# Ternary weights by two comparisons, a new order of the first half, and one joint load of value half and down weights

## The chip, the cores and the metric

One Trainium2 chip (trn2), all 8 NeuronCores, one program on each. The batch of 16 sequences is split: each core has 2 sequences of 128 tokens with 128 features, and holds all weights. The cores don't talk to each other. The metric is the device time in microseconds of the slowest core; the kernel's figure is the median of three runs. The engines of a core are TensorE (PE; PEld is its weight load), VectorE (DVE), ScalarE (ACT), GpSimd (POOL) and SyncE (SP), which here only issues transfers.

## What is computed

Four blocks, one after the other, on `x` of 16 x 128 x 128, all in fp32:

```
# L0: gated feed-forward with quantised activations and ternary down weights
scale = cond @ norm_w.T + 1
h = x * scale * rsqrt(mean(x*x) + 1e-6)
val, gate = split(h @ up_w.T)                 # 128 -> 2 x 512
h = val * gelu(gate)
s = 127 / max(max|h|, 1e-5);  hq = clip(round(h*s), -128, 127) / s
m = max(mean|down_w|, 1e-5);  wq = clip(round(down_w/m), -1, 1) * m
x = hq @ wq.T + x
# L1: transformer block, 16 heads of 8; six modulation rows from the condition
t = silu(cond @ W_t1.T + b_t1) @ W_t2.T + b_t2
g1,b1,g2,b2,a1,a2 = split(silu(t + c_embd) @ W_c.T + b_c)
x = x + a1 * (attention(layernorm(x)*g1 + b1) @ W_o.T + b_o)
x = x + a2 * (gelu_tanh((layernorm(x)*g2 + b2) @ W_f1.T + b_f1) @ W_f2.T + b_f2)
# L2: layernorm, weight, bias and tanh(cond @ lin_w.T + lin_b)
# L3: adapter with weights made from the condition
Wd_b = Wd + 0.1*(cond @ Wdd.T + bdd);  Wu_b likewise from Wdu, bdu
x = x + relu(x @ Wd_b + bd) @ Wu_b + bu
```

The layernorms use an epsilon of 1e-5.

## The kernel before

Everything is written out by hand: five instruction streams, one per engine, each in a fixed order, tied by semaphores (`s["..."]`). An engine runs its stream in order, so an instruction that waits holds everything behind it. `b` is the sequence (0 or 1), and almost each step is a small function of `b`; the order in which the functions are called at the end of each engine's block is the schedule. Each sequence has four PSUM banks (`BA`, `BB`, `BC`, `BD`); `cb` is bank `BD` of sequence 1, used for the small products from the condition and for the adapter's made weights.

**Loads (L207 to L217).** SP issues `small`, the gate half of the up weights, the value half, the down weights (256 KB each, rows of 2 KB), `wb` (W_t2, W_c and the q, k, v weights, 640 KB), four parts of the adapter's condition weights (`wdd`, `wdu`, 4 MB in all), `wc` and `wa`. ScalarE's queue issues `x`, `cpk` (vectors) and `rows` (bias rows).

**L0.** TensorE turns `x`, multiplies by the gate half (`up(b, 1)`, L354) and the value half (`up(b, 0)`). ScalarE applies Gelu (L643), VectorE makes `hid` (L808), its largest magnitude `amax` (L814), the step `s127` (L820), its inverse (L825), the output scale `osc` (L826), and `hq`, rounded by adding 1536 in fp16 (L829). TensorE turns `hq` (L387), ScalarE takes it to SBUF as `hqT` (L648), and L394 multiplies by the ternary down weights.
The ternary weights come so: ScalarE sums |w| (L654), a matmul with ones spreads the total (L369), VectorE makes mean and inverse (L836, L840), ScalarE scales the weights and adds a large constant that rounds (L666), VectorE clips (L848) and subtracts the constant, into fp16 (L851). `first_residual` (L874) makes `x1`.

**Condition.** L362 and L379 are the first and second product, each followed by bias, a tanh on ScalarE and two small steps of the silu on Pool; L555 makes the four modulation columns (`cvec`, L967), `gates(b)` (L404) the two gate rows, both into `cb`, each copied by ScalarE (L742). L373 spreads four bias rows over all partitions, copied as `rowb` (L674). Pool's `gate_rows(b)` (L279 to L291) makes gate rows and biases from them, and then the residual with bias `x1b`.

**Norms.** For each norm and sequence: `bn_stats` (L857), `bn_aggr` (L861), the variance plus epsilon (`ve`, L863), a power of -0.5 on Pool (L266), the normalised `xn` (L868), a turn on TensorE (L422), scale and bias on ScalarE.

**Attention.** q, k, v (L435, L437) after their bias rows (L428, L430). q and k are split into three bf16 parts (`first_parts` on ScalarE, `split_rest`, `second_split`, `third_split` on VectorE, copies of parts by `duplicate` on Pool and ScalarE), turned (`turned_stacks`, L450), and multiplied to scores, maxima, probabilities and values. Between these stand the adapter's matmuls (L415), whose first group waits for both copies of the gate rows, as they use the same bank.

**Order before, of what the change touches.** TensorE: `up(0,1)`, `up(0,0)`, L362, `up(1,1)`, L369, `up(1,0)`, L373, L379, warm matmul, turn of `hq(0)`, two warm matmuls, ternary product 0, L555, bias rows 0, two warm, turn of `xn(0)`, bias rows 1, projections 0, turn of `hq(1)`, gates 0, ternary product 1, gates 1, adapter, stacks 0. A warm matmul (`busy`, L332) writes a bank that nobody reads. The chains behind the projections, for both sequences, are not reordered.

Of the kernel before, what the change touches and what calls it, by code (L numbers as in the profile page):

```python
# [25 lines left out]
S = B // CORES  # L26
# [24 lines left out]
ROUND32 = 12582912.0  # L51
# [10 lines left out]
W_T2, W_C, W_QKV, NWB = 0, D, 7 * D, 10 * D  # L62
# [5 lines left out]
def build_program(nc, t_in, out):  # L68
    ctx = ExitStack()
    with ctx:  # L70
        def sb(name, shape, dt=F32):
# [21 lines left out]
        wup = sb("wup", [P, 2 * FF])  # L93
        wdown = sb("wdown", [P, FF])
        down_q = sb("down_q", [P, FF])
        down_c = sb("down_c", [P, FF])
        down16 = sb("down16", [P, NF, D], F16)
        wmean = sb("wmean", [P, 3])
# [45 lines left out]
        st = sb("st", [P, 3, S, 6])  # L144
        mv = sb("mv", [P, 3, S, 2])
        ve = sb("ve", [P, 3, S])
# [24 lines left out]
        names = """ld_cpk ld_small ld_x xT_done ld_gate ld_val ld_down ld_wb ld_rows ld_wc ld_wa  # L171
            ld_wdd1 ld_wdd2 ld_wdu1 ld_wdu2 out_written
            const_ready rows_zero spread_done rowb_ready ones_ready ident_ready ident16_ready pads_ready ones_pad_ready hl_zero hl_ready
# [3 lines left out]
            dsum_ready dtot_done wmean_ready wround_ready down16_ready   # L177
            dw_done turns_ready base_part base_ready wd_own wu_own w_ready
            u_done gate_ready hid_ready amax_ready s127_ready qs_ready osc_ready hq_ready hqTp_done hqT_ready y_done
            x1_ready x1b_ready st1_ready mv1_ready ve1_ready rstd1_ready xn1_ready xn1T_done h1T_ready  # L180
            qk_done v_done v_ready split_part split_ready dup_ready dup2_ready stackT_done qkT0_ready qkT1_ready
            s_done max_ready max_part mparts_ready maxTp_done maxT_ready st_done probs_ready
            pv_part den_done pv_done rden_ready oT_ready x2_done x2b_ready st2_ready mv2_ready ve2_ready rstd2_ready
            xn2_ready xn2T_done h2T_ready f1_done g2_ready x3_done st3_ready mv3_ready ve3_ready rstd3_ready
# [45 lines left out]
        def _(pool):  # L230
# [32 lines left out]
            def root(n, b):  # L263
                k = n + 1
                pool.wait_ge(s[f"ve{k}_ready"], b + 1)
                pool.tensor_tensor(rstd[:, n, b:b + 1], ve[:, n, b:b + 1], neghalf[:, 0:1], ALU.pow  # L266
                                   ).then_inc(s[f"rstd{k}_ready"], 1)
# [11 lines left out]
            def gate_rows(b):  # L279

                pool.wait_ge(s["rowb_ready"], 1)
                pool.wait_ge(s["araw_ready"], b + 1)
                pool.tensor_tensor(a_row[:, b].rearrange("p a d -> p (a d)"), a_raw[:, b, :],
                                   row(R_BA, 2 * D), ALU.add).then_inc(s["arow_ready"], 1)
                pool.wait_ge(s["arow_ready"], b + 1)
                pool.tensor_tensor(bias_o[:, b, :], row(R_BO), a_row[:, b, 0, :], ALU.mult).then_inc(s["bias_ready"], 1)
                pool.tensor_tensor(bias_f[:, b, :], row(R_BF2), a_row[:, b, 1, :], ALU.mult
                                   ).then_inc(s["bias_ready"], 1)
                pool.wait_ge(s["x1_ready"], b + 1)
                pool.wait_ge(s["bias_ready"], 2 * b + 1)  # L290
# [5 lines left out]
            duplicate(1)  # L296
            gate_rows(0)
            gate_rows(1)
# [29 lines left out]
        def _(pe):  # L328
# [22 lines left out]
            def up(b, j):  # L351
                pe.wait_ge(s["hT_ready"], b + 1)
                pe.wait_ge(s[("ld_val", "ld_gate")[j]], 16)
                pe.matmul(bank(b, j, FF), hT[:, b, :], wup[:, j * FF:(j + 1) * FF], start=True, stop=True  # L354
                          ).then_inc(s["u_done"], 1)
# [5 lines left out]
            for n, c0 in enumerate((S_T1, S_LIN)):  # L361
# [413 lines left out]
        def _(dve):  # L775
# [22 lines left out]
            for q in range(GD):  # L798
# [3 lines left out]
                if q >= GD - 2:  # L802
                    h.then_inc(s["hl_ready"], 1)
# [273 lines left out]
```

## Time and profile before

| | us |
|---|---|
| three runs | 54.53, 54.96, 55.21 (median 54.96) |
| profiled execution, its own time | 54.3 |
| its span on the slowest core (core 3) | 52.1 (all cores: 51.7 to 52.1) |
| busy in it: PE, PEld, DVE, ACT, POOL | 42.6, 27.8, 31.2, 25.5, 21.0 |

Times in rows are microseconds from the span's start, unless marked ns. A row of the timeline has the start, the time from the first start to the last end of a merged group, engine, line, operation, what it writes and reads, and in brackets how long the engine was idle before and what ended that. A PE row is the time to the end of a pipelined matmul; the next may start before. The chain of waits follows the last instruction back to what released each step, and gives only the share of each that nothing else covers.

### The profile page before, as it was taken

What the parts mean: (1) busy time and instruction counts of PE and PEld (TensorE: products, weight loads), DVE (VectorE), ACT (ScalarE), POOL (GpSimd) and SP (SyncE); (2) the same over time, 40 slices, a digit from 0 to 9 for tenths busy, and PEclk for the clock granted to TensorE, in tenths of its full rate; (3) what the DMA queues carried; (4) which work ended last, traced back from release to release, by engine and by line L of the source; (5) the groups of instructions that cost most, each with busy time, mean ns of one, the idle gap of its engine ahead of it and who ended that gap; (6) DMA issues with size and microseconds to landing.
All of it is one profiled execution on the core that took longest, in us unless ns stands there. A gap on an engine that the chain in (4) does not pass through costs nothing.

```text
span 52.1 us, 1252 instructions; the slowest of 8 cores (51.7 to 52.1 us)
## 1 busy us (share of the span) xinstructions
PE 42.6 (82%) x475; PEld 27.8 (53%) x475; DVE 31.2 (60%) x89; ACT 25.5 (49%) x58; POOL 21.0 (40%) x47
## 2 busy tenths in 40 slices
PE   4998849998899976998956895499998999996900
PEld 2333226543958643655616395276784979752800
DVE  2996505847996068077999879786297434541220
ACT  0194057566953368057630769009963656353200
POOL 4956880203040020400399999984040591240000
PEclk9999999999999999999999999999999999999998
DMA  0797979998999999994120001100000000000011
GB/s 0 166 183 212 232 235 363 318 315 296 321 333 384 308 333 350 320 303 173 41 72 0 0 13 50 50 0 13 0 0 0 0 0 0 0 13 0 0 50 50
DMA packets 2648, 7.16 MB, mean 137 GB/s; under 512 B 433, under 2 KB 1361, under 8 KB 2130
## 3 DMA queue, kind: packets, MB, share of 16 engines
q1 hardware_dynamic: 2352, 6.93, 43.8%
q10 hardware_dynamic: 290, 0.14, 1.2%
q8 instruction: 4, 0.07, 0.5%
q14 instruction: 2, 0.02, 0.2%
HBM read 6.68 MB, written 0.13 MB: 131 GB/s over the span
## 4 chain that ended last, share of the span: by engine, by line
PE 43%; DVE 21%; DMA 10%; issue 9%; ACT 7%; SPq 2%; POOLq 1%; POOL 1%; DVEq 0%; ACTq 0%
DMA wup<-valT_dram 10%; PE banks L354 6%; PE banks L502 5%; PE banks L415 5%; DVE nmax L909 5%; PE banks L422 3%; PE banks L435 2%; PE banks L519 2%; DVE mparts L919 2%; ACT probs L721 2%; PE banks L450 2%; DVE stack L898 2%; PE banks L530 2%; PE banks L373 2%; PE banks L510 2%
## 5 line engine op out<-in xcount | busy, mean ns | idle before, releaser
L266 POOL TENSOR_TENSOR rstd<-ve,neghalf 128x1 f32<-128x1 f32 x6 | 3.3, 553 | 10.8 <-DVE ve L863 10.8
L909 DVE TENSOR_REDUCE nmax<-banks 128x8 f32<-128x1024 f32 (+1 forms) x5 | 4.9, 1005 | 1.0 <-PE banks L470 1.0
L721 ACT ACTIVATE probs<-banks 128x1024 f32<-128x1024 f32 x4 | 3.9, 1021 | 2.9 <-PE banks L489 2.9
L354 PE MATMUL banks<-wup,hT 128*128 128x512 f32 x8 | 4.4, 634 | 1.1 <-DMA wup<-valT_dram 0.7
L332 PE MATMUL banks<-sel,identb 128*128 128x512 bf16 x13 | 3.9, 379 | 0.0
L716 ACT COPY qkT<-banks 128x1024 bf16<-128x1024 bf16 x2 | 2.0, 1012 | 3.6 <-PE banks L450 3.6
L276 POOL COPY stack<-stack 128x128 f32<-128x128 f32 x2 | 0.6, 290 | 7.6 <-ACT stack L699 7.6
L337 PE MATMUL banks<-const-bfloat16-1.0 128*128 128x512 bf16 x6 | 2.7, 623 | 0.8 <-PEq L1069 0.8
L502 PE MATMUL banks<-probs,ones_pad 128*32 128x128 f32 x64 | 2.6, 278 | 0.6 <-ACT probs L721 0.5
L450 PE MATMUL banks<-identb,stack 128*128 128x128 bf16 x32 | 2.1, 219 | 1.1 <-DVE stack L898 1.1
L727 ACT ACTIVATE g2T<-banks,cpk 128x128 f32<-128x128 f32 x8 | 2.3, 368 | 1.2 <-PE banks L519 1.2
L450 PEld LDWEIGHTS banks<-identb,stack 128*128 128x128 bf16 x32 | 1.8, 98 | 2.0 <-issue 2.0
L857 DVE BATCH_NORM_STATS2 st<-banks 128x6 f32<-128x128 f32 x4 | 1.2, 299 | 2.7 <-PE banks L514 1.4
L808 DVE SCALAR_TENSOR_TENSOR hid<-banks,rinv,gate 128x512 f32<-128x512 f32 x2 | 1.5, 746 | 2.2 <-PE banks L354 2.2
L868 DVE TENSOR_SCALAR xn<-banks,mv,rstd 128x128 f32<-128x128 f32 x4 | 1.5, 386 | 2.0 <-POOL rstd L266 2.0
L643 ACT ACTIVATE gate<-banks,rinv 128x512 f32<-128x512 f32 x2 | 1.4, 687 | 2.6 <-PE banks L354 2.6
L415 PE MATMUL banks<-wdd,hl 128*32 128x256 f32 x32 | 2.1, 384 | 0.5 <-issue 0.5
L305 POOL TENSOR_TENSOR wf_s<-wc,a_row 128x512 f32<-128x512 f32 x2 | 2.5, 1272 | 0.0
L634 ACT ACT_TABLE_LOAD x1 | 1.3, 1283 | 2.4 <-DVE rows L776 2.4
L354 PEld LDWEIGHTS banks<-wup,hT 128*128 128x128 f32 x8 | 1.2, 189 | 2.3 <-issue 1.5
L519 PE MATMUL banks<-h2T,wc 128*128 128x128 f32 x16 | 2.2, 281 | 0.2 <-ACT h2T L680 0.2
L502 PE MATMUL banks<-probs,v_pad 128*32 128x128 f32 x64 | 2.3, 274 | 0.0
(152 smaller groups left out, 115.9 us busy)
## 6 DMA issues: line engine op xcount, KB each, us to landing
wdd<-wdd_dram SPq DMA_DIRECT2D x2, 1024.0 KB, 11.8
wdu<-wdu_dram SPq DMA_DIRECT2D x2, 1024.0 KB, 17.0
wb<-wb_dram SPq DMA_DIRECT2D x1, 640.0 KB, 7.4
wc<-wc_dram SPq DMA_DIRECT2D x1, 576.0 KB, 18.9
wup<-gateT_dram SPq DMA_DIRECT2D x1, 256.0 KB, 4.1
wup<-valT_dram SPq DMA_DIRECT2D x1, 256.0 KB, 5.4
wdown<-downT_dram SPq DMA_DIRECT2D x1, 256.0 KB, 5.9
wa<-wa_dram SPq DMA_DIRECT2D x1, 256.0 KB, 19.9
```

Of the source, the lines that this page charges most:

```text
L266: pool.tensor_tensor(rstd[:, n, b:b + 1], ve[:, n, b:b + 1], neghalf[:, 0:1], ALU.pow).then_inc(s[f"rstd{k}_ready"], 1)
L305: pool.tensor_tensor(wf2_s[:, b, :, :], wc[:, W_F2:W_F2 + FF].rearrange("p (c d) -> p c d", d=D), a_row[:, b, 1, :].unsqueeze(1).broadcast ...
L332: pe.matmul(bank(b, i, NC * P), identb[:, :], sel[:, :, :].rearrange("p c k -> p (c k)"), start=True, stop=True)
L337: pe.matmul(bank(0, BD, NC * P), one[:, 0:P], one, start=True, stop=True)
L354: pe.matmul(bank(b, j, FF), hT[:, b, :], wup[:, j * FF:(j + 1) * FF], start=True, stop=True).then_inc(s["u_done"], 1)
L415: mm = pe.matmul(cb[j * STRIP:(j + 1) * STRIP, n * S * D:(n + 1) * S * D], hl[:, o:o + STRIP], w[:, i, j, :], start=(i == 0), stop=(i == G ...
L450: mm = pe.transpose(t[:, (w * NC + c) * P:(w * NC + c + 1) * P], stack[:, b, w, hf, JU * c:JU * (c + 1), :].rearrange("p h r -> p (h r)"), ...
L502: mm = pe.matmul(pb[b][c * STRIP:(c + 1) * STRIP, (BA, BB)[den], 0:P], w, probs[:, b, hf, j, c * P:(c + 1) * P], start=(slot == 0), stop=( ...
L519: pe.matmul(hidden_bank(b, c), wc[:, W_F1 + c * D:W_F1 + (c + 1) * D], h2T[:, b, :], start=True, stop=True).then_inc(s["f1_done"], 1)
L721: act.activation(probs[:, b, hf, :, :], pb[b][:, JU * hf:JU * (hf + 1), :], ACT.Exp, scale=SM_SCALE).then_inc(s["probs_ready"], 1)
L727: act.activation(g2T[:, b, c, :], hidden_bank(b, c), ACT.Gelu_apprx_tanh, bias=vec(V_BF1 + c)).then_inc(s["g2_ready"], 1)
L909: dve.tensor_reduce(nmax[:, b, lo:hi], pb[b][:, lo:hi, :].rearrange("p j (c k) -> p j c k", k=P), AX_X, ALU.max, negate=True).then_inc(s[" ...
```

## The change

1. The value half and the down weights are one tensor (`valdownT`, 128 rows of 4 KB) and one transfer into `vald`; the gate half has its own tile. W_t2 leaves `wb` and comes by a transfer of its own behind them. `up(b, 0)` and the sum of |w| wait for the joint transfer.
2. The ternary weights are `(w < -m/2) - (w > m/2)`, that is, with the sign turned, by two comparisons on VectorE; the output scale uses -m. ScalarE's scaling and two VectorE passes go. The total goes to bank `BC` of sequence 1 and doesn't wait for `tanb`.
3. VectorE quantises `hq(0)` before it touches the total; `osc` is made after the ternary weights. `hidden(1)`, `largest(1)` and what follows move behind `xn(0)`. The four `hl` products move from before `hidden(0)` to behind the first aggregate.
4. TensorE: `up(1,0)` moves behind the ternary product 0; L373 behind the gate products; `gates(1)` and `gates(0)` follow projections 0, into two banks, with no copy between; the turn of `hq(1)`, bias rows 1 and ternary product 1 come after them. Fewer warm matmuls stand before L555 and more before the ternary product.
5. ScalarE follows: `hqT(0)` before the tanh of `z2`; `hqT(1)` and `rowb` after the gate copies and before `duplicate(0)`.
6. The epsilon is put into the statistics as a third group with zero count, so `bn_aggr` gives the variance with epsilon; `ve` goes, and Pool takes the root from `mv`. Two small memsets at the start prepare that.
7. Pool makes the rows of both sequences, then both `x1b`.

The diff, cut to its core:

```diff
-            sp.dma_start(wup[:, FF:2 * FF], t_in["gateT"]).then_inc(s["ld_gate"], 16)
-            sp.dma_start(wup[:, 0:FF], t_in["valT"]).then_inc(s["ld_val"], 16)
-            sp.dma_start(wdown[:, :], t_in["downT"]).then_inc(s["ld_down"], 16)
+            sp.dma_start(wgate[:, :], t_in["gateT"]).then_inc(s["ld_gate"], 16)
+            sp.dma_start(vald[:, :], t_in["valdownT"]).then_inc(s["ld_vald"], 16)
+            sp.dma_start(wt2[:, :], t_in["wt2"]).then_inc(s["ld_wt2"], 16)
             sp.dma_start(wb[:, :], t_in["wb"]).then_inc(s["ld_wb"], 16)
...
@@ gpsimd @@
+            gate_rows(1)
             gate_rows(0)
-            gate_rows(1)
+            residual_bias(0)
+            residual_bias(1)
...
@@ tensor @@
             pe.wait_ge(s["dsum_ready"], 1)
-            pe.wait_ge(s["tanb_ready"], 1)
-            pe.matmul(cb[:, 0:1], ones[:, :], wmean[:, 0:1], start=True, stop=True).then_inc(s["dtot_done"], 1)
-            up(1, 0)
-            pe.wait_ge(s["ld_rows"], 16)
-            pe.matmul(bank(0, BD, 4 * D), ident[:, 0:1].broadcast_to([P, P]), rows[:, R_BA:R_BA + 4 * D],
-                      start=True, stop=True).then_inc(s["spread_done"], 1)
-            pe.wait_ge(s["ld_wb"], 16)
-            pe.wait_ge(s["s1_ready"], 1)
-            pe.wait_ge(s["wmean_ready"], 1)
-            pe.matmul(cb[:, 0:S], wb[:, W_T2:W_T2 + D], z1[:, 3, :], start=True, stop=True
-                      ).then_inc(s["vec2_done"], 1)
+            pe.matmul(bank(1, BC, 1), ones[:, :], wmean[:, WM_SUM:WM_SUM + 1], start=True, stop=True
+                      ).then_inc(s["dtot_done"], 1)
...
             def gates(b):
-                if b:
-                    pe.wait_ge(s["araw_ready"], b)
-                else:
-                    pe.wait_ge(s["cvec_ready"], 1)
-                pe.matmul(cb[:, 0:2 * D], z2[:, 3, b:b + 1].broadcast_to([P, P]), wb[:, W_C + 4 * D:W_C + 6 * D],
+                pe.wait_ge(s["cvec_ready"], 1)
+                pe.matmul(bank(1, (BD, BC)[b], 2 * D), z2[:, 3, b:b + 1].broadcast_to([P, P]), wb[:, W_C + 4 * D:W_C + 6 * D],
...
-            busy(1, 1, BC)
+            busy(2, 0, BD)
             turned_hidden(0)
-            busy(2, 1, BC)
+            busy(1, 0, BD)
+            pe.wait_ge(s["ld_wt2"], 16)
+            pe.wait_ge(s["s1_ready"], 1)
+            pe.wait_ge(s["tanb_ready"], 1)
+            pe.matmul(cb[:, 0:S], wt2[:, :], z1[:, 3, :], start=True, stop=True).then_inc(s["vec2_done"], 1)
+            busy(2, 0, BD)
             ternary_down(0)
+            up(1, 0)
+            pe.wait_ge(s["ld_wb"], 16)
             pe.wait_ge(s["s2_ready"], 1)
...
             mm.then_inc(s["cvec_done"], 1)
+            busy(1, 0, BD)
+            turned_norm(0, 0, BC, "xn1_ready", "xn1T_done")
             projections_bias(0)
-            busy(2, 1, BC)
-            turned_norm(0, 0, BC, "xn1_ready", "xn1T_done")
+            busy(1, 0, BD)
+            projections(0)
+            gates(1)
+            gates(0)
+            pe.matmul(bank(0, BD, 4 * D), ident[:, 0:1].broadcast_to([P, P]), rows[:, R_BA:R_BA + 4 * D],
+                      start=True, stop=True).then_inc(s["spread_done"], 1)
+            pe.wait_ge(s["araw_ready"], 1)
+            turned_hidden(1)
             projections_bias(1)
-            projections(0)
-            turned_hidden(1)
-            gates(0)
             ternary_down(1)
-            gates(1)
...
@@ scalar @@
-            act.activation(down_q[:, :], wdown[:, :], ACT.Copy, bias=ROUND32, scale=wmean[:, 2:3]
-                           ).then_inc(s["wround_ready"], 1)
+            turned_hidden(0)
             act.wait_ge(s["z2_ready"], 1)
             act.activation(z2[:, 1, :], z2[:, 0, :], ACT.Tanh, scale=0.5).then_inc(s["th2_ready"], 1)
-            turned_hidden(0)
             act.activation(warm[:, :], neghalf[:, 0:1], ACT.Exp)
-            act.wait_ge(s["spread_done"], 1)
-            act.copy(rowb[:, :], bank(0, BD, 4 * D)).then_inc(s["rowb_ready"], 1)
...
             normed(0, G1, BC, "xn1T_done", h1T, "h1T_ready")
-            turned_hidden(1)
             first_parts(0)
+            gates(1)
             gates(0)
             placed_values(0)
-            gates(1)
+            turned_hidden(1)
+            act.wait_ge(s["spread_done"], 1)
+            act.copy(rowb[:, :], bank(0, BD, 4 * D)).then_inc(s["rowb_ready"], 1)
             duplicate(0)
...
@@ vector @@
+            dve.memset(st[:, :, :, 6:8], 0.0).then_inc(s["eps_ready"], 1)
+            dve.memset(st[:, :, :, 8:9], 1e-5 * D).then_inc(s["eps_ready"], 1)
...
+            hidden(0)
+            largest(0)
+            step(0)
+            quantise(0)
+            dve.wait_ge(s["dtot_done"], 1)
+            total = bank(1, BC, 1)
+            for n, (f, op) in ((WM_HALF, (0.5, ALU.max)), (WM_NEGHALF, (-0.5, ALU.min)), (WM_NEG, (-1.0, ALU.min))):
+                dve.tensor_scalar(wmean[:, n:n + 1], total, f / (D * FF), f * 1e-5, ALU.mult, op
+                                  ).then_inc(s["wmean_ready"], 1)
+            dve.wait_ge(s["wmean_ready"], 2)
+            dve.tensor_scalar(down_up[:, :], wdown, wmean[:, WM_HALF:WM_HALF + 1], None, ALU.is_gt
+                              ).then_inc(s["dup16_ready"], 1)
+            dve.wait_ge(s["dup16_ready"], 1)
+            dve.scalar_tensor_tensor(out=down16[:, :, :].rearrange("p c d -> p (c d)"), in0=wdown,
+                                     scalar=wmean[:, WM_NEGHALF:WM_NEGHALF + 1], in1=down_up[:, :],
+                                     op0=ALU.is_lt, op1=ALU.subtract).then_inc(s["down16_ready"], 1)
+            out_step(0)
...
             moments(0, 0)

             dve.wait_ge(s["ld_cpk"], 16)
             for q in range(GD):
                 r = slice(CD * q, CD * (q + 1))
...
             dve.wait_ge(s["cvec_done"], 1)
...
-            largest(1)
             normed(0, x1[:, 0, :], 0)
+            hidden(1)
+            largest(1)
             step(1)
             quantise(1)
+            out_step(1)
             split_rest(0)
+            second_split(0)
             first_residual(1)
-            second_split(0)
             third_split(0)
```

## Rows read from the trace of the kernel before

**Rows 1.** Head of the page of the profiled execution, slowest core (core 3).
```profile
span 52.1 us, 1252 instructions; the slowest of 8 cores (51.7 to 52.1 us)
...
PEclk9999999999999999999999999999999999999998
```

**Rows 2.** Chain that ended last: start us, us on the chain, what.
```profile
1.62 5.42 DMA wup<-valT_dram
...
9.98 0.97 PE banks L354 x2
10.95 0.86 PE banks L373 x2
...
16.06 0.44 PE banks L428 x2
...
17.53 0.24 PE banks L387 x4
...
41.71 0.43 PE banks L332 x2
```

**Rows 3.** DMA issues: out, in, queue, count, KB each, us to landing.
```profile
wb<-wb_dram SPq DMA_DIRECT2D x1, 640.0 KB, 7.4
...
wup<-valT_dram SPq DMA_DIRECT2D x1, 256.0 KB, 5.4
wdown<-downT_dram SPq DMA_DIRECT2D x1, 256.0 KB, 5.9
```

**Rows 4.** Windows 4 to 8 and 8 to 12 us; last: PEclk, DMA share, GB/s.
```profile
4.00:8.00 4.00, 2.94 (x9) 1.00 (x9) 1.47 (x8) 1.20 (x5) 3.02 (x8) 1.00 0.93 240
8.00:12.00 4.00, 4.00 (x17) 2.22 (x17) 2.42 (x9) 2.52 (x7) 0.39 (x2) 1.00 1.03 323
```

**Rows 5.** Timeline, 8 to 15.7 us: the way to the first `xn`.
```profile
8.39 0.75 DVE L808 SCALAR_TENSOR_TENSOR hid<-banks,rinv,gate 128x512 f32<-128x512 f32 x1 [2.19 <-PE banks L354]
...
9.18 0.69 DVE L814 TENSOR_REDUCE amax<-hid 128x1 f32<-128x512 f32 x1
...
10.02 0.16 DVE L836 TENSOR_SCALAR wmean<-banks 128x1 f32<-128x1 f32 x1 [0.15 <-PE banks L369]
10.09 0.14 DVE L820 TENSOR_SCALAR s<-amax 128x1 f32<-128x1 f32 x1
...
10.47 0.49 DVE L829 TENSOR_SCALAR hq<-hid,qs 128x512 f16<-128x512 f32 x1
...
12.55 0.43 DVE L851 TENSOR_SCALAR down<-down_c 128x512 f16<-128x512 f32 x1
...
13.16 0.38 PE L394 MATMUL banks<-down,hqT 128*128 128x128 f16 x4 [0.35 <-ACT hqT L648]
...
13.38 1.01 PE L555 MATMUL banks<-z,wb 128*128 128x2 f32 x8
...
13.58 0.35 DVE L874 SCALAR_TENSOR_TENSOR x<-banks,osc,x 128x128 f32<-128x128 f32 x1
...
14.58 0.16 DVE L967 TENSOR_TENSOR cvec<-banks,cpk 128x8 f32<-128x8 f32 x1
...
15.33 0.34 DVE L868 TENSOR_SCALAR xn<-x,mv,rstd 128x128 f32<-128x128 f32 x1
```

**Rows 6.** Timeline, 17.7 to 22.7 us: up to the turned stacks.
```profile
17.79 0.60 ACT L648 ACTIVATE hqT<-banks 128x512 f16<-128x512 f16 x1 [1.23 <-PE banks L387]
...
20.19 1.50 PE L415 MATMUL banks<-wdd,hl 128*32 128x256 f32 x24 [0.51 <-issue]
20.29 0.50 ACT L692 COPY stack<-stack 128x128 bf16<-128x128 bf16 x2
...
21.62 1.07 PE L450 MATMUL banks<-identb,stack 128*128 128x128 bf16 x16
```

**Rows 7.** Timeline, the last norm of the second sequence.
```profile
45.83 0.15 DVE L863 TENSOR_SCALAR ve<-mv 128x1 f32<-128x1 f32 x1
...
46.06 0.55 POOL L266 TENSOR_TENSOR rstd<-ve,neghalf 128x1 f32<-128x1 f32 x1 [1.46 <-DVE ve L863]
```

More of the change, by code:

```diff
@@ L50 @@
 ROUND16 = 1536.0
-ROUND32 = 12582912.0
+WM_SUM, WM_NEG, WM_HALF, WM_NEGHALF = range(4)
 SM_SCALE = float(DH) ** -0.5
@@ L92, in build_program @@
         rowb = sb("rowb", [P, 4 * D])
[L93 to L96, printed above, removed]
+        wgate = sb("wgate", [P, FF])
+        vald = sb("vald", [P, 2 * FF])
+        wval, wdown = vald[:, 0:FF], vald[:, FF:2 * FF]
+        down_abs = sb("down_abs", [P, FF])
+        down_up = sb("down_up", [P, FF], F16)
         down16 = sb("down16", [P, NF, D], F16)
-        wmean = sb("wmean", [P, 3])
+        wmean = sb("wmean", [P, 4])
+        wt2 = sb("wt2", [P, D])
         wb = sb("wb", [P, NWB])
@@ L352, in up @@
                 pe.wait_ge(s["hT_ready"], b + 1)
-                pe.wait_ge(s[("ld_val", "ld_gate")[j]], 16)
-                pe.matmul(bank(b, j, FF), hT[:, b, :], wup[:, j * FF:(j + 1) * FF], start=True, stop=True
+                pe.wait_ge(s[("ld_vald", "ld_gate")[j]], 16)
+                pe.matmul(bank(b, j, FF), hT[:, b, :], (wval, wgate[:, :])[j], start=True, stop=True
                           ).then_inc(s["u_done"], 1)
@@ L651, in _ @@
             gelu(0)
-            act.wait_ge(s["ld_down"], 16)
-            act.activation(down_q[:, :], wdown[:, :], ACT.Abs, accum_out=wmean[:, 0:1]).then_inc(s["dsum_ready"], 1)
+            act.wait_ge(s["ld_vald"], 16)
+            act.activation(down_abs[:, :], wdown, ACT.Abs, accum_out=wmean[:, WM_SUM:WM_SUM + 1]
+                           ).then_inc(s["dsum_ready"], 1)
             act.wait_ge(s["ld_cpk"], 16)
@@ L740, in gates @@
             def gates(b):
-                act.wait_ge(s["arow_done"], b + 1)
-                act.copy(a_raw[:, b, :], cb[:, 0:2 * D]).then_inc(s["araw_ready"], 1)
+                act.wait_ge(s["arow_done"], S - b)
+                act.copy(a_raw[:, b, :], bank(1, (BD, BC)[b], 2 * D)).then_inc(s["araw_ready"], 1)
             normed(0, G1, BC, "xn1T_done", h1T, "h1T_ready")
-            turned_hidden(1)
             first_parts(0)
+            gates(1)
             gates(0)
             placed_values(0)
-            gates(1)
+            turned_hidden(1)
+            act.wait_ge(s["spread_done"], 1)
+            act.copy(rowb[:, :], bank(0, BD, 4 * D)).then_inc(s["rowb_ready"], 1)
             duplicate(0)
@@ L796, in _ @@
                                   ).then_inc(s["hT_ready"], 1)
-            dve.wait_ge(s["ld_cpk"], 16)
-            for q in range(GD):
-                r = slice(CD * q, CD * (q + 1))
-                h = dve.tensor_scalar(hl[r, WIN + S * q:WIN + S * (q + 1)], cpk[r, V_COND:V_COND + S], 0.1, None,
-                                      ALU.mult)
-                if q >= GD - 2:
-                    h.then_inc(s["hl_ready"], 1)
             def hidden(b):
@@ L825, in quantise @@
                 dve.reciprocal(qs[:, b:b + 1], s127[:, b:b + 1]).then_inc(s["qs_ready"], 1)
-                dve.tensor_scalar(osc[:, b:b + 1], s127[:, b:b + 1], wmean[:, 1:2], None, ALU.mult
-                                  ).then_inc(s["osc_ready"], 1)
                 dve.wait_ge(s["qs_ready"], b + 1)
@@ L964, in _ @@
             moments(0, 0)
+            dve.wait_ge(s["ld_cpk"], 16)
+            for q in range(GD):
+                r = slice(CD * q, CD * (q + 1))
+                h = dve.tensor_scalar(hl[r, WIN + S * q:WIN + S * (q + 1)], cpk[r, V_COND:V_COND + S], 0.1, None,
+                                      ALU.mult)
+                if q >= GD - 2:
+                    h.then_inc(s["hl_ready"], 1)
             dve.wait_ge(s["cvec_done"], 1)
```

70 lines of the change are left out of this document (30 added, 40 removed).

## Prediction

> **What bounds the kernel now.** I read the page's head, then the chain of waits, then the timeline of the first 22 us, and last the DMA views. The profiled execution took 54.3 us; its slowest core spans 52.1 us [rows 1], so 2.2 us lie around the span. All sums below are differences against that execution; the median of the three runs shown is 54.96 us, 0.66 above it, and I carry the difference over to the median.
>
> The chain [rows 2] begins with a transfer, not with an engine: the value half of the up weights is issued at 1.62 and lands 5.42 us later, at 7.04. From there one chain runs to the end with no large hole. TensorE multiplies by it and VectorE starts `hid` at 8.39 [rows 5]. Whatever moves 7.04 moves the end by as much. The second thing to see is what stands between 8.39 and 13.58, where `x1` of the first sequence starts: `hid`, `amax`, then `wmean` at 10.02 (waiting for the matmul of the mean), `hq` at 10.47, and after that the three passes that round the down weights, the last being `down` at 12.55, so that L394, the product with the ternary weights, starts at 13.16. The third thing is that `xn` of the first sequence starts only at 15.33, behind `cvec` (14.58) and the 0.68 us reduction L814 of the second sequence. The granted clock is 1.00 in these stretches and the engines of the queue are busy with transfers until past 12 us [rows 4].
>
> **The transfers.** SP issues as many transfers as before, one every 0.43 us or so: gate, then value and down in one of 512 KB with 4 KB rows, then W_t2 (64 KB, 512 B rows), then the rest of `wb`. So `wb` is issued no later, and it lands at 2.56 + 7.4 = 9.96 now [rows 3] while its first reader would come at about 13.4; 64 KB more ahead of it is hidden by over 3 us. W_t2 is wanted at about 11.3.
> What isn't hidden is the value half. It landed at 7.04 on its own, and the down weights behind it at 2.09 + 5.9 = 7.99 [rows 3]. Now the first product waits for both. If the rate stays what it was, the price is 7.99 - 7.04 = +0.95. If the longer rows go at the rate of the next stretch, where rows are 5 and 8 KB, 524,288 bytes take 1.62 us at 323 GB/s in place of 2.18 us at 240 GB/s [rows 4], and both land at 7.99 - 0.56 = 7.43: +0.39. A lower end is 0: it can't be much earlier than the value half alone. I take +0.39, because the two stretches differ in row size more than in anything else visible (DMA share 0.93 and 1.03), and keep 0 and +0.95.
> The Trainium skill, "Perfetto Trace Analysis", section "DMA Optimizations", has a rule on each side: batching 2 KB into 4 KB or 8 KB raises throughput, and splitting a transfer lets work start sooner when the DMA engines are idle. Here they are not idle; by the first rule alone I would have to say about +0.4 and by the second +0.95.
>
> **First sequence up to `x1`** (times as if the value half still landed at 7.04). `amax` ends at 9.87. `s` no longer stands behind the mean: it starts at 9.89 in place of 10.09, and by the same 0.38 us from `s` to `hq` [rows 5], `hq` runs from 10.27 to 10.76. The sum of |w| needs nothing new, and its matmul is done at 9.98 (before `wmean` at 10.02), off this path. Then come three small reads of the total, some 0.1 us apart at 0.16 us each: until 10.97. The first comparison is one scalar operation, fp16 from fp32 in SBUF, the form of `down` [rows 5]: 0.43, until 11.40. The second is a scalar_tensor_tensor with both inputs in SBUF. No row shows it. Below it is the 0.43 of `down`, above it the 0.75 of `hid` (the same operation, one input in PSUM); a 512 element pass in SBUF at one element a step is `amax`, 0.69. I take 0.70, until 12.12.
> The Trainium skill, "VectorE: DVE Perf Modes", section on the TRN2 errata, gives (N+151)/0.96 ns for an fp32 pass over two tensors, 691 ns at 512; the sum would be the same to 0.01.
> The turned `hq` is not last: TensorE turns it at 10.8, ScalarE's copy takes 0.60 as in [rows 6] and ends at 11.8. So L394 starts at 12.14 in place of 13.16 and `x1` at 12.56 in place of 13.58: -1.02. The Copy on ScalarE and two passes on VectorE that went are not a further gain, they are this one.
>
> **From `x1` to the projections.** Here most of it is given back once: up(1,0) (L354, 0.97 [rows 2]) was ahead of all this and now stands between the ternary product and the modulation matmuls L555 (1.01 [rows 5]). TensorE: 12.14 + 0.24 + 1.02 + 1.01 = 14.41, `cvec` at 14.43 (14.58 before). VectorE waits for it, in order, with the normalisation behind it; statistics, the four `hl` products (moved here; each at most the 0.2 us of a small operation, as `wmean`, 0.8 together) and Pool's root all end by 14.2, under that wait. If they did not, each would cost its excess. But `hidden(1)` and the reduction now come behind `xn`: it starts at 14.52, not 15.33: **-0.81**. TensorE then has the turn, the bias pair (0.44 for L428 [rows 2], and half of that for L430, which has half the columns), one warm matmul of 0.21 (half of L332 x2 [rows 2]), and the projections, over at about 16.75 where [rows 2] have 17.53: -0.78.
>
> **From the projections to the turned stacks.** Before: 17.53 to 20.19, 2.66 us, with 0.51 us of waiting ahead of the adapter at its end [rows 6], for the copy of the second gate row; the second gate product could only follow the copy of the first, both using one bank. Now it is two gate products of 0.44 (as L428), the spread of rows 0.86 (L373 [rows 2], moved here from 10.95, where it stood before anything late), the turn of `hq(1)` 0.24, the bias pair 0.66, and the ternary product 0.24: 2.88. ScalarE's copy of the turned `hq(1)` (0.60 [rows 6]) lies beside the bias pair, 0.66, and only just. So the adapter starts at 16.75 + 2.90 = 19.65 and L450 at 19.65 + 1.43 = 21.08 (21.62 before): **-0.54** stays of 0.78.
> The wait that is late next: ScalarE now copies `hqT(1)`, then `rowb` (512 columns, as `hqT` 0.60 or less), and only then the duplicates; their last pair (0.50, at 20.29 in [rows 6]) ends at about 20.9. VectorE's third split stands behind `x1(1)`, ends at 20.66. Both are under 21.08, by 0.2 and 0.4.
>
> **The norms.** The epsilon inside the aggregate removes one small VectorE operation from each of six norms, with its semaphore: from `ve` at 45.83 to the root at 46.06, 0.23 [rows 7]. Five of the six lie beside other work (the first under the wait for `cvec`, the others under TensorE); the last norm of the second sequence is the tail's only work: **-0.23**. The aggregate reads 9 values for 6; I take nothing for it, up to 0.05. The two small memsets are issued at about 2 us; hidden, as the value half's product waits until 7.04; uncovered, 0.2.
>
> **Sum.** -0.54 - 0.23 + 0.39 = -0.38. Span 51.7, profiled time 53.9, median 54.96 - 0.38 = **54.6 us**. No more than 2%, 1.1 us, can be told from no change by a measurement of this kernel, so I forecast no change that can be told.
>
> **Rivals.**
> *The order is worth more.* The merged rows land with no delay (0), and the second stretch does not grow: -0.78 - 0.23 = -1.01, 53.9 us; with the lower price of the second comparison (0.43, -0.27 on the path, since the copy of `hq` allows 0.3) up to -1.3, 53.7. For it: the down weights, issued 0.47 later than the value half, take only 0.5 longer to land [rows 3], so most of those 5 us is not a matter of how many bytes are ahead. Against it: the counted TensorE work from projections to adapter is 0.2 longer, not shorter.
> *The joint transfer is what decides, slower than before.* Place: the first product of the value half. Price: +0.95, no gain in rate from longer rows: -0.77 + 0.95 = +0.18, 55.1 us. It turns the sign once both land later than 7.04 + 0.77 = 7.81. For it: the down weights landed 0.95 behind the value half, and nothing of before shows 4 KB rows. Against it: 240 against 323 GB/s. This is where the splitting rule of "DMA Optimizations" in the Trainium skill's "Perfetto Trace Analysis" would lead.
> *ScalarE's queue in the second half.* If `hqT(1)` is late by 0.3 (the turn now waits behind the spread), then the ternary product, `x1(1)`, the third split and the duplicates are all late, and the stacks are turned at 21.5: -0.1 - 0.23 + 0.39 = 0, 55.0 us. For it: slack of only 0.0 and 0.2 us in two places. Against: nothing in those rows varies by 0.3.
> *A lower clock.* The change makes new holes in TensorE's work at 10.4, 11.8 and 14.7, all below 0.4 us; the present one of 0.51 us ahead of the adapter [rows 6] left it at 1.00 [rows 1]. Little.
>
> **Chances.** Forecast 0.50; order worth more 0.20; transfer decides 0.15; ScalarE's queue 0.12; the clock or another 0.03. The range takes in the price ends: low with -0.27, no delay and half of the second stretch's growth, -1.2 (53.8); high +0.95 with the queue's 0.2 on top, +0.4 (55.4). Faster than 53.9 (over 2%): 0.19, most of it the first rival with its low price; slower than 56.1: 0.05; between, 0.76.
>
> **What would show it.** Right: the chain starts with the joint transfer, landing near 7.4; `hq` 0.2 earlier relative to it, the second comparison near 0.70, L394 5.1 us after the landing (6.1 before), `xn` of the first sequence behind `cvec` with VectorE waiting, first turn of the stacks 14.0 us after the landing (14.6 before), no `ve`. Wrong: a landing at 7.1 or at 8; `cvec` not waited for; stacks waiting for the duplicates or the third split; granted clock below 1.

## The result, and the profile after

| | before | after |
|---|---|---|
| median of 20 runs, us | 54.64 (54.17 to 57.77) | 55.09 (54.53 to 57.28) |
| ratio to before | | 1.0078 [1.0048, 1.0107] |
| span of core 3 in the profiled execution, us | 52.1 | 52.0 |

The change is slower, by 0.43 us (0.0078 x 54.64). I had forecast 0.38 us less, so I missed by 0.8 us. I had also said that nothing under 2% could be told from no change; the interval, 0.5 to 1.1% slower, does tell it. The profiled execution after took 55.97 us, more than the median, since one core was disturbed in it (last section); the ratio leaves such executions out, and I read core 3, whose rows of before stand ahead of the prediction.

The chain of waits, core 3, after (start, us on the chain, what):
```profile
1.63 5.90 DMA vald<-valdownT_dram
7.66 1.11 PE banks L362 x2
8.88 0.76 DVE hid L806
...
12.76 0.40 PE banks L391 x4
...
15.03 0.35 DVE xn L870
...
17.29 0.87 PE banks L398 x4
18.15 0.86 PE banks L566 x2
19.23 0.49 PE banks L422 x2
20.01 0.38 PE banks L391 x4
20.39 1.43 PE banks L409 x24
21.83 1.00 PE banks L444 x16
```
It still begins with a transfer [rows 2], but this one takes 5.90 us and not 5.42, and on core 3 it lands earliest of all eight. The issues of the joint transfer, us to landing, on cores 0 and 1 (first two rows) and core 3:
```profile
vald<-valdownT_dram SPq DMA_DIRECT2D x1, 512.0 KB, 6.7
vald<-valdownT_dram SPq DMA_DIRECT2D x1, 512.0 KB, 6.0
...
vald<-valdownT_dram SPq DMA_DIRECT2D x1, 512.0 KB, 5.9
```
Over the eight cores it is 5.9 to 6.7 us, so a landing at 7.5 to 8.3; the seven undisturbed cores start the value half's product between 7.66 and 8.45, middle one 7.92. Before, the six cores that I read start it between 6.80 and 7.18, middle 7.1. The down weights by themselves landed at 7.6 to 8.2 on the eight cores of before (issued at 2.09, 5.5 to 6.1 us): the joint transfer lands when its later half landed before, no sooner. The windows 4 to 8 and 8 to 12 us of core 3, columns as in [rows 4]:
```profile
4.00:8.00 4.00, 2.63 (x9) 1.11 (x10) 0.78 (x4) 1.66 (x6) 3.00 (x8) 1.00 0.98 248
8.00:12.00 4.00, 3.60 (x20) 1.90 (x19) 2.95 (x10) 1.77 (x7) 0.39 (x2) 1.00 1.03 326
```
248 GB/s against 240 with rows of 2 KB, and 326 against 323 in the next stretch. Over all cores the first window has 195 to 261 after and 220 to 255 before (mean 242 and 237), so 248 against 240 is within what cores differ by. These windows also hold the gate half and, after, W_t2; experiments 2 and 3 compare the rows without that. Hardly anything of the step from 240 to 323 was for row size.

The timeline of core 3 shows the small steps of the new order:
```profile
10.77 0.49 DVE L825 TENSOR_SCALAR hq<-hid,qs 128x512 f16<-128x512 f32 x1
11.17 0.28 DVE L843 TENSOR_SCALAR wmean<-banks 128x1 f32<-128x1 f32 x3
...
11.43 0.49 DVE L846 TENSOR_SCALAR down_up<-vald,wmean 128x512 f16<-128x512 f32 x1
11.95 0.75 DVE L849 SCALAR_TENSOR_TENSOR down<-vald,wmean,down_up 128x512 f16<-128x512 f32 x1
...
14.95 0.17 DVE L977 TENSOR_TENSOR cvec<-banks,cpk 128x8 f32<-128x8 f32 x1 [0.28 <-PE banks L556]
```
The order does its work. Counted from the start of `hid`, which stands 1.35 us behind the landing in both kernels, with the starts of core 3:

| from `hid`, us | before | after | forecast |
|---|---|---|---|
| ternary product 0 | 4.77 | 3.88 | -1.02 |
| `xn` of sequence 0 | 6.94 | 6.15 | -0.81 |
| adapter | 11.80 | 11.44 | -0.54 |
| turn of the stacks | 13.23 | 12.88 | -0.54 |
| from there to the last result | 27.56 | 27.46 | -0.23 |

The last two stretches are the same on every core, the disturbed one included: 12.88 to 12.89 and 27.45 to 27.47 us after, 13.23 to 13.24 and 27.55 to 27.58 before. What differs between cores lies ahead of `hid`, in when the transfer lands and how soon its product is done.

In sum -0.35 - 0.10 = -0.45, where I had -0.77. What is left of the 0.43 is put down to the landing: 0.43 + 0.45 = +0.88 for it, against +0.39. That is a remainder; experiment 1 measures it by itself.

### The profile page after: what moved, and what is told of

Same layout as the page of the kernel before. It is cut to its first block, busy times and chain, and to the rows that moved or that the text cites. A ratio compares the mean times of both kernels' runs of the same rounds, so it can differ in the third digit from the quotient of the medians.

```text
span 53.8 us, 1260 instructions; the slowest of 8 cores (52.0 to 53.8 us)
## 1 busy us (share of the span) xinstructions
PE 45.2 (84%) x477; PEld 28.9 (54%) x477; DVE 31.4 (58%) x86; ACT 25.1 (47%) x57; POOL 21.0 (39%) x47
## 4 chain that ended last, share of the span: by engine, by line
PE 48%; DVE 22%; DMA 10%; issue 6%; ACT 5%; POOLq 1%; POOL 1%; SPq 1%; DVEq 0%; ACTq 0%
DMA wgate<-gateT_dram 10%; PE banks L362 9%; PE banks L496 5%; PE banks L409 5%; DVE nmax L911 5%; PE banks L416 3%; DVE mparts L921 2%; PE banks L513 2%; PE banks L429 2%; ACT probs L721 2%; PE banks L444 2%; DVE stack L900 2%; PE banks L422 2%; PE banks L524 2%; PE banks L398 2%
## 5 line engine op out<-in xcount | busy, mean ns | idle before, releaser
L268 POOL TENSOR_TENSOR rstd<-mv,neghalf 128x1 f32<-128x1 f32 x6 | 3.3, 553 | 11.4 <-DVE mv L866 11.4
L340 PE MATMUL banks<-sel,identb 128*128 128x512 bf16 x15 | 5.3, 429 | 0.0
L362 PE MATMUL banks<-wgate,hT 128*128 128x512 f32 x4 | 3.2, 886 | 0.3 <-DMA wgate<-gateT_dram 0.3
L362 PE MATMUL banks<-vald,hT 128*128 128x512 f32 x4 | 3.0, 840 | 0.0
```

The lines of the kernel that those rows point to most:

```text
L268: pool.tensor_tensor(rstd[:, n, b:b + 1], mv[:, n, b, 1:2], neghalf[:, 0:1], ALU.pow).then_inc(s[f"rstd{k}_ready"], 1)
L340: pe.matmul(bank(b, i, NC * P), identb[:, :], sel[:, :, :].rearrange("p c k -> p (c k)"), start=True, stop=True)
L362: pe.matmul(bank(b, j, FF), hT[:, b, :], (wval, wgate[:, :])[j], start=True, stop=True).then_inc(s["u_done"], 1)
```

## The experiments

Ten kernels ran. "Ratio" is against the kernel before. As a check, each has the time that its own trace gives: the difference of `hid` to stacks and of stacks to last result against before (13.23 + 27.56 = 40.79 us), with no change in the landing.

**1. After, with two separate transfers again.** The rest of the change stays.
```diff
-            sp.dma_start(vald[:, :], t_in["valdownT"]).then_inc(s["ld_vald"], 16)
+            sp.dma_start(wval, t_in["valT"]).then_inc(s["ld_val"], 16)
+            sp.dma_start(wdown, t_in["downT"]).then_inc(s["ld_down"], 16)
...
-                pe.wait_ge(s[("ld_vald", "ld_gate")[j]], 16)
+                pe.wait_ge(s[("ld_val", "ld_gate")[j]], 16)
```


> The changed kernel with value half and down weights again in two transfers of 2 KB rows; W_t2 stays by itself and the new order stays. Theory A (the wait for the joint transfer is what made the kernel slower; the order itself gains): the value half lands near 7.0 us in place of 7.85 (median of cores), everything behind it keeps its distances (turned stacks 14.2 to 14.3 us after the landing), so 0.85 us less than the changed kernel and about 0.5 us less than before: ratio to before 0.990 (0.985 to 0.995). Theory B (the landing moved by chance, between executions; the new order costs by itself): landing as in the changed kernel or no help from it, ratio 1.004 to 1.010.

Measured: 54.24 us, 0.992 [0.9878, 0.9963]. `hid` to stacks 12.88, stacks to last 27.45, each as after; the sum says -0.46, the measured times -0.44. The DMA issues of core 3:
```profile
vald<-valT_dram SPq DMA_DIRECT2D x1, 256.0 KB, 3.9
vald<-downT_dram SPq DMA_DIRECT2D x1, 256.0 KB, 5.1
```
On this core the value half landed at 5.5, and TensorE's own work ahead of it was later. Seven cores start the product at 6.40 to 7.11. The joint load alone turns a gain of 0.44 us into a loss of 0.43: 0.86 us (1.0078 - 0.992 of 54.65).

**2. Before, with the joint transfer only.** The reverse of experiment 1, on the old order.
```diff
-            sp.dma_start(wup[:, 0:FF], t_in["valT"]).then_inc(s["ld_val"], 16)
-            sp.dma_start(wdown[:, :], t_in["downT"]).then_inc(s["ld_down"], 16)
+            sp.dma_start(vald[:, :], t_in["valdownT"]).then_inc(s["ld_vald"], 16)
```


> The kernel before with nothing changed but the one transfer of 4 KB rows for value half and down weights; W_t2 stays in wb. Theory A: the product with the value half starts near 8.0 us in place of 7.1, nothing takes it back: +0.85 us, ratio 1.015 (1.010 to 1.020). Theory B: ratio 0.997 to 1.003. My own estimate of before the result (longer rows land at 7.43) would give +0.39, ratio 1.007.

Measured: 1.0206 [1.0153, 1.0259], +1.13 us. `hid` to stacks stays at 13.24; the transfer takes 5.8 to 7.0 us from its issue, and the product starts at 7.58 to 8.77, middle 8.2. The whole loss lies ahead of `hid`.

**3. Before, 2 KB rows kept, but the first product waits for both transfers.** This separates waiting from row length.
```diff
                 pe.wait_ge(s[("ld_val", "ld_gate")[j]], 16)
+                if j == 0:
+                    pe.wait_ge(s["ld_down"], 16)
```


> The kernel before, value half and down weights in two transfers of 2 KB rows as ever; only the product with the value half now also waits for the down weights. This tells the wait for 256 KB more from the length of the rows. Theory A1 (the wait is all; 4 KB rows bring nothing): the product starts at 7.9 to 8.1 us as in e2_before_joint, ratio 1.013 to 1.022. Theory A2 (the 4 KB rows themselves land later than two lots of 2 KB rows): the product starts at 7.6 to 7.8 us, and the ratio is 0.005 or more below that of e2, 1.008 to 1.014.

Measured: 1.014 [1.0025, 1.0256], +0.77 us, a wide interval. The granted clock of five cores in its trace was 0.95 to 0.97, so I read only landings and the start of the product. Cores 3 (first pair) and 4:
```profile
wup<-valT_dram SPq DMA_DIRECT2D x1, 256.0 KB, 5.7
wdown<-downT_dram SPq DMA_DIRECT2D x1, 256.0 KB, 6.4
...
wup<-valT_dram SPq DMA_DIRECT2D x1, 256.0 KB, 5.0
wdown<-downT_dram SPq DMA_DIRECT2D x1, 256.0 KB, 5.3
```
The down weights are issued at 2.10, so they land between 7.4 and 8.5; the joint transfer of experiment 2 lands between 7.4 and 8.6. On the seven cores where the row of the product can be told, it starts at 7.81 to 8.67, middle 8.0 (8.2 in experiment 2). Short rows and one wait cost about what long rows and one wait cost. The row length buys nothing here that I can see, and the wait is the price. The intervals of experiments 2 and 3 overlap, so a few tenths for or against the long rows stay open.

**4. Before, with the epsilon in the statistics only.**
```diff
-                dve.tensor_scalar(ve[:, n, b:b + 1], mv[:, n, b, 1:2], 1e-5, None, ALU.add
-                                  ).then_inc(s[f"ve{n + 1}_ready"], 1)
...
+                dve.wait_ge(s["eps_ready"], 2)
                 dve.bn_aggr(mv[:, n, b, :], st[:, n, b, :]).then_inc(s[f"mv{n + 1}_ready"], 1)
```


> The kernel before with the epsilon in the statistics alone (no ve, aggregate over 9 values). Theory: 0.23 us off the tail from aggregate to root of the last norm, the other five norms hidden: ratio 0.996 (0.993 to 0.998). Rival: the aggregate over 9 values and the two memsets eat it, 0.999 to 1.002.

Measured: 0.9909 [0.987, 0.9948], -0.50 us, twice what I expected. `hid` to `xn` fell from 6.94 to 6.77 and stacks to last from 27.56 to 27.29: -0.44 by the trace. In the old order the first norm was on the path as well. Kernel before, core 3:
```profile
14.51 0.15 DVE L863 TENSOR_SCALAR ve<-mv 128x1 f32<-128x1 f32 x1
...
14.65 0.68 DVE L814 TENSOR_REDUCE amax<-hid 128x1 f32<-128x512 f32 x1
14.74 0.56 POOL L266 TENSOR_TENSOR rstd<-ve,neghalf 128x1 f32<-128x1 f32 x1 [1.72 <-DVE ve L863]
```
From the aggregate to `xn` VectorE never stands still: `ve`, `cvec`, the second sequence's reduction, then `xn` at 15.33. The root on Pool ends at 15.30, so both ways to `xn` go through `ve`.

**5. Experiment 1 without the epsilon trick**, so order and comparisons alone.
```diff
+                dve.tensor_scalar(ve[:, n, b:b + 1], mv[:, n, b, 1:2], 1e-5, None, ALU.add
+                                  ).then_inc(s[f"ve{n + 1}_ready"], 1)
```


> As e1_after_split, but with ve back in all norms: the new order and the comparisons alone, without joint transfer and without the epsilon in the statistics. Theory: in e1 the first norm's ve would be hidden under the wait for cvec, the tail's is not, so +0.25 us on e1 (0.992): 0.996 to 0.999, so that the order by itself is worth 0.1 to 0.2 us only. Rival: the order is worth the 0.5 us that I had forecast and e3's gain was mostly between chips: 0.990 to 0.993.

Measured: 0.999 [0.995, 1.0031]. `hid` to `xn` 6.15, as with the trick (now `cvec` is waited for), `hid` to stacks 12.87, stacks to last 27.73. The sum is -0.36 + 0.17 = -0.19. So the trick is worth 0.28 in the new order, all behind the stacks: against experiment 1, the last norm of the second sequence with what follows takes 3.58 and not 3.40 us from the aggregate to the last result, and from the aggregate of that sequence's middle norm to the next aggregate it is 3.10 and not 3.01. The order loses 0.17 behind the stacks, of which I had nothing. Where that goes, the timeline shows (kernel before, then after; VectorE's cast of the maxima beside Pool's scaling of W_f2):
```profile
30.92 2.50 POOL L305 TENSOR_TENSOR wf_s<-wc,a_row 128x512 f32<-128x512 f32 x2
32.73 0.72 DVE L919 CAST mparts<-nmax 128x16 bf16<-128x16 f32 x1
33.48 0.17 DVE L923 TENSOR_TENSOR mparts<-nmax,mparts 128x16 bf16<-128x16 f32 x1
```
```profile
31.23 2.49 POOL L313 TENSOR_TENSOR wf_s<-wc,a_row 128x512 f32<-128x512 f32 x2
32.78 0.97 DVE L921 CAST mparts<-nmax 128x16 bf16<-128x16 f32 x1
33.79 0.17 DVE L925 TENSOR_TENSOR mparts<-nmax,mparts 128x16 bf16<-128x16 f32 x1
```
A cast of 16 columns takes 0.72 and 0.97 us and ends, both times, within 0.04 us of the end of Pool's pair (33.42 and 33.72). Counted from the stacks, Pool's pair starts at 9.30 before (30.92 - 21.62) and 9.47 after (31.23 - 21.76); the cast ends at 11.83 and 11.99. By this reading VectorE waits for Pool, and Pool is 0.17 later. The next two experiments test the first half of that; that the 0.17 comes from it alone rests on these rows.

**6. Experiment 1, with Pool's `wf_s` behind `w_base` and behind the maxima's parts.**
```diff
@@ gpsimd @@
-            for b in range(S):
-                pool.tensor_tensor(wf2_s[:, b, :, :], ...
...
+            pool.wait_ge(s["mparts_ready"], S)
+            for b in range(S):
+                pool.tensor_tensor(wf2_s[:, b, :, :], ...
```


> As e1_after_split; on Pool the base weights of the adapter go ahead of the gated down weights of the block (wf_s, 1.25 us each), and these wait until the second sequence's maxima parts are made. Theory: the cast of 16 columns to bf16 ahead of the second maxima turn took 0.97 us in the changed kernel because Pool had a long operation on, and would take 0.17: 0.6 to 0.8 us less than e1, ratio 0.977 to 0.981. Rival: the cast is long by itself or Pool's next operations hold it as long: ratio within 0.003 of e1's.

Measured: 0.9961 [0.9906, 1.0016]; the gain did not come. Core 3:
```profile
31.70 0.56 POOL L315 TENSOR_SCALAR w_tenth<-wa 128x128 f32<-128x128 f32 x1
31.94 0.18 DVE L924 CAST mparts<-nmax 128x16 bf16<-128x16 f32 x1
...
32.76 2.50 POOL L323 TENSOR_TENSOR wf_s<-wc,a_row 128x512 f32<-128x512 f32 x2
...
33.04 1.01 DVE L1015 TENSOR_SCALAR c<-tanb,cpk 128x2 f32<-128x2 f32 x1
...
34.09 1.20 DVE L1019 TENSOR_SCALAR c<-c,cpk 128x2 f32<-128x2 f32 x1
35.20 0.94 DVE L939 RECIPROCAL rden<-banks 128x128 f32<-128x128 f32 x1
```
The cast is 0.18 now, as the theory has it, though Pool isn't idle beside it: `w_tenth` is, and doesn't hold it. But two operations of two columns, further down VectorE's stream, now stand beside `wf_s`: 1.01 and 1.20 us (0.28 and 0.33 in the kernel after), the first ending with Pool's first product, the second with its second. The reciprocal of the softmax is behind them. The wait moved, and stacks to last is 27.44.

**7. Experiment 6, with `wf_s` behind these two operations as well.**
```diff
-            pool.wait_ge(s["mparts_ready"], S)
+            pool.wait_ge(s["c2_ready"], 1)
```


> As e7_split_pool (the changed kernel with two separate transfers, wf_s behind w_base), but wf_s waits for the last c2 operation. Theory: e7's gain of about 1 us, which was taken back at the c2 operations (1.01 and 1.20 us long), now arrives: stacks to last result 27.45 -> 26.4, ratio to the kernel before 0.975 to 0.98. Rival: the time is lost elsewhere again and the ratio stays at e7's 0.996.

Measured: 0.9748 [0.9691, 0.9805], -1.38 us. Core 3:
```profile
32.36 0.17 DVE L924 CAST mparts<-nmax 128x16 bf16<-128x16 f32 x1
...
33.45 0.28 DVE L1015 TENSOR_SCALAR c<-tanb,cpk 128x2 f32<-128x2 f32 x1
...
33.77 0.23 DVE L1019 TENSOR_SCALAR c<-c,cpk 128x2 f32<-128x2 f32 x1
33.90 0.95 DVE L939 RECIPROCAL rden<-banks 128x128 f32<-128x128 f32 x1
34.08 2.51 POOL L323 TENSOR_TENSOR wf_s<-wc,a_row 128x512 f32<-128x512 f32 x2 [0.86 <-DVE c L1019]
35.41 0.29 DVE L944 TENSOR_TENSOR oT<-banks,rden 128x128 f32<-128x128 f32 x1 [0.56 <-PE banks L499]
```
Both are short, and stacks to last falls from 27.44 to 26.65. The reciprocal (from PSUM) and Pool lie side by side with no loss. I had expected 26.4: behind the reciprocal, VectorE now waits 0.56 us for TensorE (last row).

**8. Experiment 1, with the spread of the bias rows ahead of the first ternary product.** It replaces two warm matmuls there, `rowb` is copied earlier, and two later warm matmuls write another bank.
```diff
@@ tensor @@
-            busy(2, 0, BD)
+            pe.wait_ge(s["ld_rows"], 16)
+            pe.matmul(bank(0, BD, 4 * D), ident[:, 0:1].broadcast_to([P, P]), rows[:, R_BA:R_BA + 4 * D], ...
             ternary_down(0)
...
             gates(0)
-            pe.matmul(bank(0, BD, 4 * D), ident[:, 0:1].broadcast_to([P, P]), rows[:, R_BA:R_BA + 4 * D], ...
```


> As e1_after_split, and the product that spreads the bias rows (0.86 us) moved from behind the gate products into the place of two warm matmuls ahead of the first ternary product, where TensorE waits for the weights; its copy on ScalarE goes ahead of the first modulation. Theory: TensorE's stretch from projections to adapter (3.10 us in the changed kernel) shortens by up to 0.86, less by what the turned hq(1) is late (VectorE makes it at 10.1 us after the landing): 0.5 to 0.7 us less than e1, ratio to before 0.978 to 0.984. Rival: the chain of hidden, largest, hq(1) on VectorE and ScalarE's copy take its place at once and less than 0.2 us is gained over e1.

Measured: 0.9808 [0.9764, 0.9851], -1.05 us. `hid` to stacks 12.26: the 0.62 us more come from moving this matmul, which in the change stands between projections and adapter, where TensorE is the path (L566 in the chain above), though nothing before Pool's gate rows reads what it makes.

**9. Experiment 8 with experiment 6's order on Pool, and the gate rows and residual biases ahead of the duplicate of the second sequence.** The scaling of W_o now also waits for the first maxima's parts (last line).
```diff
+            gate_rows(1)
             root(0, 1)
-            duplicate(1)
-            gate_rows(1)
             gate_rows(0)
             residual_bias(0)
             residual_bias(1)
+            duplicate(1)
+            pool.wait_ge(s["mparts_ready"], 1)
```


> As e4_split_spread with e7's Pool order, and also the gate rows and residual biases moved ahead of duplicate(1), and nothing of Pool's beside the second sequence's splits: the second split's cast (0.70 us in the changed kernel, 0.29 in the first sequence) and the third split (0.95 against 0.49) should fall to the first sequence's times. Theory: 0.8 by e7's part, 0.41 + 0.46 by the splits, 0.14 by the first maxima parts: 1.6 us less than e4 (0.981), less what then waits: ratio 0.950 to 0.960. Rival: Pool's work only moves onto other steps of the path (third split of the first sequence, root of its norm): 0.965 to 0.980.

Measured: 52.07 us, 0.9546 [0.9482, 0.9609], -2.5 us. With `rowb` early, Pool makes the rows while it would stand idle, and the split of the second sequence finds it at rest. Core 3, kernel after, then this one:
```profile
26.00 0.74 POOL L286 TENSOR_TENSOR a_row<-a_raw,rowb 128x256 f32<-128x256 f32 x1
26.19 0.70 DVE L894 CAST stack<-qk_rest 128x256 bf16<-128x256 f32 x1
...
26.93 0.95 DVE L900 TENSOR_TENSOR stack<-qk_rest,stack 128x128 bf16<-128x128 f32 x2
```
```profile
24.73 0.29 DVE L898 CAST stack<-qk_rest 128x256 bf16<-128x256 f32 x1
...
25.06 0.49 DVE L904 TENSOR_TENSOR stack<-qk_rest,stack 128x128 bf16<-128x128 f32 x2
```
0.41 and 0.46 us less for the same operations. Stacks to last: 26.08.

**10. Experiment 9 with the wait of experiment 7.**
```diff
-            pool.wait_ge(s["mparts_ready"], S)
+            pool.wait_ge(s["c2_ready"], 1)
```


> As e8_split_spread_pool, but Pool's two products for wf_s wait for the last of VectorE's two small c2 operations instead of for the second maxima parts. Theory (a VectorE operation that starts beside Pool's long SBUF operations is held until one of them ends): the two c2 operations, 0.67 and 1.20 us in e8, fall back to about 0.3 each, the reciprocal behind them starts about 1.1 us earlier, and Pool's root, which now follows the end of wf_s, gives back 0.1 to 0.2. Stacks to last result 26.1 -> 25.1, ratio to the kernel before 0.935 to 0.94. Rival (the two operations were long for another cause, or the reciprocal is held by the sums of the probabilities): stacks to last result stays at 26.0, ratio 0.955.

Measured: 51.87 us, 0.9506 [0.9452, 0.956], the fastest kernel of the study. Stacks to last 25.64, not the 25.1 expected. The two operations did fall to 0.28 and 0.23, and the reciprocal, counted from the stacks, starts at 11.55 in place of 12.92, but what follows it gained 0.44 only, with the 0.56 us of waiting for TensorE of experiment 7 here too. Against experiment 9 (0.9546) the intervals overlap, so this last step isn't shown by the times, only by the trace.

The sums by trace beside the measured differences, us: experiment 1 -0.46 and -0.44; 4 -0.44 and -0.50; 5 -0.19 and -0.05; 6 -0.47 and -0.21; 7 -1.26 and -1.38; 8 -1.08 and -1.05; 9 -2.45 and -2.49; 10 -2.88 and -2.70. They differ by up to 0.26 us: the landing changes from one execution to the next, and the intervals are 0.4 to 0.6% of 54.6 us to each side. So the 0.17 and 0.28 us of experiment 5 are shown by the traces and not by the times.

## Why the prediction was wrong

**The transfers: the step that failed.** I said "I take +0.39, because the two stretches differ in row size more than in anything else visible". They differ in time too, the first being the start of the kernel's loads, and row size turned out not to be the difference: 248 GB/s with the long rows in the first stretch. Why the first stretch is slower, no run was made to show. My own upper bound, +0.95, was what the rows gave without any assumption, and the three measurements of it are 0.86, 1.13 and 0.77. With 0.88 in place of 0.39 my sum is +0.11 and not -0.38. What happened is what I had as the rival "the joint transfer is what decides", with the landing near its price (0.86 measured, +0.95 forecast); in total it had +0.18, because the gains beside it were also set too high. Its turning point, a landing at 7.81, was passed on four of eight cores, and two more landed within 0.05 us of it. There was a second mistake: I priced one core. A core's landing varies, and the time is that of the slowest; before, six cores lay within 0.4 us of each other, and with the joint load seven lay within 0.8 (7.66 to 8.45).
The Trainium skill has both rules, "Perfetto Trace Analysis", section "DMA Optimizations": batching from 2 KB to 4 KB can raise throughput, and splitting may let work start sooner where the DMA engines are mostly idle. Here the split did gain (0.86 us in experiment 1), though the DMA engines were not idle (share 0.97 in its window 4 to 8 us, core 3); the first rule is not borne out (248 against 240 GB/s).

**First sequence up to `x1`.** Right in kind, 0.13 us short: `hq` 0.2 us earlier from `hid` (1.89 against 2.08), the second comparison 0.75 where I took 0.70. The first comparison was 0.49 where I had the 0.43 of `down`, and the steps together are 0.1 longer than I added up; so L391 came 0.89 earlier, not 1.02.

**To the projections.** `cvec` is waited for (0.28 us in the row above), `xn` is 0.79 earlier, forecast 0.81, and the projections end 0.73 earlier (8.41 us from `hid`, 9.14 before), forecast 0.78. My sum counts `up(1,0)` as 1.02, while the row it names has 0.97.

**To the stacks.** Right in kind, short in size. From the projections (17.29) to the adapter's first matmul, 20.32 in the timeline by which I forecast, it is 3.03 us, not 2.90 (the chain counts to 20.39). The chain has the places: the bias pair of the second sequence takes from 19.23 to 20.01, 0.78 where I had 0.66, and the ternary product 0.38 to the adapter where I had 0.24. With the 0.05 from above that makes the step from -0.54 to -0.35. The copy of the turned `hq(1)` was not late, and the rival on ScalarE's queue did not happen.

**The norms.** -0.23 was the last norm's `ve`; the trick brings 0.28 behind the stacks (experiments 1 and 5), 0.18 of it at the last norm and 0.1 at the second sequence's middle norm, which I had taken to lie beside TensorE's work. So "five of the six lie beside other work" was false, of the kernel before also for the first norm (experiment 4).

**Not in the prediction at all.** The order loses 0.17 us behind the stacks, where a short VectorE operation waits for Pool. The rows of before that show it (a cast of 16 columns at 0.72 us) lay in a stretch that I hadn't read, since the change didn't touch it. It only moved Pool against VectorE.

Sum in the same steps: +0.88 landing, -0.35 stacks, -0.27 norms behind them (27.73 to 27.46), +0.17 wait for Pool: +0.43. The landing is the remainder, so the sum closes by how it is made; 0.86 is its own measurement.

## What to carry to other kernels

Where the chain begins with a transfer, as here, split it so that the first reader waits for its own bytes only, and price a joint one with the landing of the last byte on the slowest core, not with a rate from another stretch. A change in order that moves an engine by 0.2 us can be partly given back at a place that it never touches; after each move look for operations that take a multiple of their usual time. Here 1.4 of the 2.5 us of experiment 9 lay in such places.

## What the runs showed of the hardware

Some of Pool's products hold up short operations of VectorE. The cast of 16 columns from SBUF, the two operations on 2 columns, and the cast and subtraction of the second split took 0.17 to 0.49 us beside an idle Pool (experiments 9 and 10) and 0.67 to 1.20 beside Pool's products in SBUF; those of experiment 6 ended with them. Moving Pool's products away took the long times away each time (experiments 6, 7 and 9). Not every pair does this: the same cast took 0.18 us beside Pool's `w_tenth`, which multiplies one tensor by a constant (experiment 6). The reciprocal, which reads PSUM, took 0.95 us beside `wf_s` in experiment 7, as elsewhere. That Pool is slowed in turn is not shown.
The Trainium skill, "SBUF — State Buffer", section "Who interferes with whom", says that the two engines share one pair of ports, under an exclusive lock, for casts and scalar operations of VectorE in a two-port mode and for those with two SBUF inputs; the trace agrees for Pool's products (0.97 us for the cast beside `wf_s`), and not for `w_tenth` (0.18 us), where the measurement decides. That page makes the one that comes first the winner, and in the rows shown Pool was always first.

The disturbed core of the profiled execution, core 2:
```profile
6.78 2.05 PE L362 MATMUL banks<-wgate,hT 128*128 128x512 f32 x2 [0.30 <-DMA wgate<-gateT_dram]
8.62 1.92 PE L362 MATMUL banks<-vald,hT 128*128 128x512 f32 x2
```
Here the same products took nearly twice the 1.10 us of other cores, though the mean granted clock of this core was 1.00. This core's gate half had landed only at 6.65. Experiment 1 had such a core too, core 7 (1.91 and 1.78 us), and there the gate half landed at 4.8, so a late landing isn't what the two have in common. What sets it off was not tried.
